# A mask moved to VectorE, a shared MLP chunk, and a reordered first stage in a five-stage transformer kernel

## What was changed

First stage: the value products (`values`) come before the transposes of the next queries; their first half takes a turn of the bank of its own ring (`long_ring`), the second one follows the transposed denominators. VectorE, no longer ScalarE, copies those denominators, and multiplies the outputs in the same sub. The norm of a finished sum (`norm_of_sum`) comes a sub later, the front of a block a sub earlier. GpSimd waits by a semaphore in place of a drain. The 71 expert numbers are packed eight to a word, three bits each, read once into nine registers, and shifted and masked there.

Local attention: the mask product is gone; `tensor_tensor_reduce` on VectorE adds the mask to the scores of one head, writes the sum to SBUF and takes its maximum; the exponentials read that sum.

Gated MLP: the last 42 gate rows and 42 value rows share one product of 128 columns (`end`, the gate from column 64), which comes first; unused rows are zero, and the second layer takes all 128 rows of that chunk.

```diff
@@ first stage
-                order += [("rT", n)]
+                order += [("rT", n), ("pv1", n)]
+                long_order += [("pv0", n)]
...
-                order += [("pv0", n), ("pv1", n)]
...
+                def done(r):
+                    r.then_inc(pool_step, 1)
+                    pool.wait_ge(pool_step, next(steps))
...
-                    for b in fronts(n + 1):
+                    for b in fronts(n + 2):
                         if b:
                             root(b)
                     if q is not None:
+                        root_of_sum(q)
                         for u in range(2 * q + 4, min(2 * q + 6, NSUBS)):
                             gather(u)
-                        root_of_sum(q)
...
+                def owner_numbers():
+                    _, words = nc.values_load_multi_w_load_instructions(
+                        owner[0:1, :], engines=[mybir.EngineType.PE], min_val=0, max_val=8 ** 8 - 1)
+                    return [(words[t // 8] >> (3 * (t % 8))) & 7 for t in range(TILES)]
...
                     if sub(n) is not None:
                         turn_rden(n)
+                        values(n)
                     for b in fronts(n)[1:2]:
                         gate(b)
                     if sub(n + 2) is not None:
                         turn_qk(n + 2)
-                    if sub(n) is not None:
-                        values(n)
...
+                    if pair(n - 1) is not None:
+                        norm_of_sum(pair(n - 1))
...
                 def outputs(u):
-                    dve.wait_ge(*ring.copied(("rT", u), 0))
+                    copy(("rT", u), rdenT[:, :, :].rearrange("p a b -> p (a b)"), ring.bank(("rT", u))[:, 0:C])
+                    dve.drain()
...
@@ local attention
-                    for b in (x, 2 + x):
-                        pe.matmul(wide[:, b, :], identb[:, :], mask[:, int(s == 0), :, :].rearrange("p a b -> p (a b)"),
-                                  start=True, stop=False)
...
-                        r = act.activation(probs[:, b, half, :], wide[:, b, half * 2 * P:(half + 1) * 2 * P], ACT.Exp,
+                        r = act.activation(probs[:, b, half, :], probs[:, b, half, :], ACT.Exp,
...
-                    if x == 0:
-                        dve.tensor_scalar(scale[:, :], rr[:, s % 2, 0, :], QK_SCALE, None, ALU.mult)
-                    for odd in range(2):
-                        dve.tensor_reduce(mx[:, heads].rearrange("p (a o) -> p o a", o=2)[:, odd, :],
-                                          wide[:, 2 * odd + x, :].rearrange("p (a k) -> p a k", a=2), AX, ALU.max)
+                    dve.tensor_scalar(scale[:, heads], rr[:, s % 2, 0, heads], QK_SCALE, None, ALU.mult)
+                    for h in range(x * H8 // 2, (x + 1) * H8 // 2):
+                        b, half = place(h)
+                        dve.tensor_tensor_reduce(probs[:, b, half, :], wide[:, b, half * 2 * P:(half + 1) * 2 * P],
+                                                 maskf[:, int(s == 0), :], 1.0, -3e38, ALU.add, ALU.max, mx[:, h:h + 1])
...
@@ gated MLP
-        for m in range(HCH):
+        turns = [full] + list(range(full))
+        order += ["end"]
+        for m in range(full):
             order += [f"g{m}", f"a{m}"]
         order += ["xT0", "xT1"] + [f"y{s}" for s in range(SUBS)]
...
+                    first_layer("end", [part[:, :, :, :].rearrange("p c t n -> p c (t n)") for part in (end_high, end_low)],
+                                slice(0, P))
+                    for m in range(full):
+                        for t in (1, 0):
+                            first_layer(place(t, m)[0], [part[:, :, t, :] for part in (w1_high, w1_low)], slice(m * P, (m + 1) * P))
```

More of the change, by code:

```diff
@@ L210, in build @@
                             [ffn[0], attention[1], ffn[1], linear] if n == 0 else [])
-            local_ffn(nc, buffers, sems("f_"), banks, wide, shared, t_in, scratch, ffn[n], mid, dst)
+            local_ffn(nc, buffers, sems("f_"), banks, wide, shared, t_in, scratch, ffn[n], n, mid, dst)
             if n == 0:
@@ L753, in values @@
                     tags = [(f"pv{o}", u) for o in range(2)]
-                    for tag in tags:
-                        pe.wait_ge(*ring.space(tag, 0))
+                    rings = (long_ring, ring)
+                    for own_ring, tag in zip(rings, tags):
+                        pe.wait_ge(*own_ring.space(tag, 0))
                     flat = v[:, u % 2, :, :].rearrange("p b c -> p (b c)")
@@ L793, in turn_hidden, with layer @@
                     mm.then_inc(ring.full(tag), 1)
[L795 to L802, removed]
+                def owner_numbers():
+                    _, words = nc.values_load_multi_w_load_instructions(
+                        owner[0:1, :], engines=[mybir.EngineType.PE], min_val=0, max_val=8 ** 8 - 1)
+                    return [(words[t // 8] >> (3 * (t % 8))) & 7 for t in range(TILES)]
+                def layer(t, k, expert):
                     tag, source = (("H", t), ("X", t)) if k == 0 else (("Y", t), ("hT", t))
@@ L823, in _ @@
                         pe.wait_ge(owner_ready, 1)
+                        expert = owner_numbers()
                         pe.wait_ge(split, PIECES)
@@ L835, in _ @@
                             if t >= 0:
-                                layer(t, 1)
+                                layer(t, 1, expert)
                     if sub(n) is not None:
@@ L929, in _ @@
                 act.wait_ge(setup_done, 1)
-                for n in range(FIRST, LAST + 2):
+                for n in range(FIRST, LAST + 3):
                     if n == MID:
@@ L963, in _ @@
                         exponentials(n + 1, 1)
-                    for b in fronts(n + 1):
+                    for b in fronts(n + 2):
                         if b:
                             front_norm(b)
-                    if pair(n) is not None:
-                        norm_of_sum(pair(n))
             @block.vector
@@ L1168, in _ @@
                 dve.memset(every[:, :], 1.0)
+                for i in range(8):
+                    dve.memset(eights[:, i:i + 1], float(8 ** i))
                 dve.tensor_copy(limits[:, :], limits_i[:, :])
@@ L1211, in _ @@
                         sum_stats(q)
-                    for b in fronts(n + 1):
+                    if sub(n + 1) is not None:
+                        maxima(n + 1, 1)
+                    if sub(n) is not None:
+                        outputs(n)
+                    for b in fronts(n + 2):
                         if b:
                             front_stats(b)
-                    if sub(n + 1) is not None:
-                        maxima(n + 1, 1)
                     for b in fronts(n)[1:2]:
@@ L1235, in local_attention @@
         sb = buffers(ctx, "d_")
-        ident, identb, neghalf = shared["ident"], shared["identb"], shared["neghalf"]
+        ident, neghalf = shared["ident"], shared["neghalf"]
         maskf = sb("maskf", [P, 2, 2 * P])
-        mask = sb("mask", [P, 2, 2, 2 * P], BF16)
         xin = sb("xin", [P, SUBS, C])
@@ L1757, in _, with local_ffn @@
                 add(NB - 1, SUBS - 1)
-def local_ffn(nc, buffers, sem, banks, wide, shared, t_in, scratch, w, src, dst):
+def local_ffn(nc, buffers, sem, banks, wide, shared, t_in, scratch, w, layer, src, dst):
     ctx = ExitStack()
@@ L1848, in body @@
                                        ALU.add).then_inc(xb_ready, 1)
-                    for m, r in enumerate(rows):
-                        if more and m == 3:
+                    for k, m in enumerate(turns):
+                        r = rows[m]
+                        if more and k == 3:
                             front(i + 1)
-                        pool.wait_ge(*ring.copied(f"a{m}", i))
-                        pool.tensor_tensor(u_low[0:r, m, :], u[0:r, m % 2, :], u_high[0:r, m, :].bitcast(F32),
+                        pool.wait_ge(*ring.copied(place(0, m)[0], i))
+                        pool.tensor_tensor(u_low[0:r, m, :], u[0:r, k % 2, :], u_high[0:r, m, :].bitcast(F32),
                                            ALU.subtract).then_inc(u_low_ready, 1)
@@ L1869, in body, with first_layer @@
                     pe.wait_ge(x_low_ready, i + 1)
[L1870 to L1873, removed]
-                                cols = slice(m * P, (m + 1) * P)
-                                mm = split_product(pe, ring.bank(tag)[:, :],
-                                                   (w1_high[:, c, t, cols], w1_low[:, c, t, cols]),
-                                                   (xT_high[:, c, :], xT_low[:, c, :]), c == 0, c == NCH - 1)
-                            mm.then_inc(ring.full(tag), 1)
+                    def first_layer(tag, weights, cols):
+                        pe.wait_ge(*ring.space(tag, i))
+                        for c in range(NCH):
+                            mm = split_product(pe, ring.bank(tag)[:, :], [part[:, c, cols] for part in weights],
```

(52 more changed lines are left out.)

101 lines of the change are left out of this document (51 added, 50 removed).

## The computation

```python
# 1. grouped attention (groups of 64 tokens, 16 heads of 16) + mixture of experts (top 2 of 8), layer norm
att = softmax(where(causal, einsum('bghqd,bghkd->bghqk', rmsnorm(q), rmsnorm(k)) * scale, -max))
x = x + einsum('bghqk,bghkd->bghqd', att, v) @ w_proj
comb = zeros.at[n, topk_i].add(topk_s)                     # gate scores of the two best experts
h = maximum(einsum('nd,edh->neh', xf, w1) + b1, 0.0)
out = einsum('ne,ned->nd', comb, einsum('neh,ehd->ned', h, w2) + b2)
# 2 and 4. local attention (8 heads of 64, window of 128 and the one before), on shifted tokens
q, k = rotary_xpos(l2norm(q) * qs, l2norm(k) * ksc)
sim = where(mask, -max, einsum('bhwid,bhwjd->bhwij', bq * 8, bk))
x = x + einsum('bhwij,bhwjd->bhwid', softmax(sim), bv) @ wo
# 3 and 5. gated MLP, on shifted, normed tokens; hidden size 682
a, g = split(layernorm(h) @ w1 + b1, 2)
x = x + (a * gelu(g)) @ w2 + b2
# 6. linear attention and an MLP of 1024, after the two layers
```

## Baseline

| | us |
|---|---|
| median of 3 runs (lowest, highest) | 2851.88 (2850.24, 2858.26) |
| profiled execution, its own time | 2857.33 |
| profiled execution, span | 2855.3 |

### One profiled run, no edit

One profiled execution on the slowest core, in us unless ns is written; L12 is line 12 of the kernel. 1 busy time (PEld: TensorE's weight loads), 2 busy tenths in 40 slices (PEclk: granted clock), 3 DMA queues, 4 the chain that ended last, 5 costly groups with the idle time before them and its releaser, 6 DMA issues. The chain is left out here.

```text
span 2855.3 us, 59523 instructions
## 1 busy us (share of the span) xinstructions
PE 2478.7 (87%) x22144; PEld 1967.1 (69%) x22208; DVE 1691.7 (59%) x3438; ACT 1300.9 (46%) x3733; POOL 951.3 (33%) x803
## 2 busy tenths in 40 slices
PE   5788887885999999699869999996997689999989
PEld 4566887553777777488747777775886467777677
DVE  4554454665777777556457777775554566666551
ACT  4577343873555556332136555653231233333322
POOL 2455001554444444234344444441433111111120
PEclk8789998987999999899989999998999789999998
DMA  6113232336000001112110001101213533333310
GB/s 227 42 62 103 90 110 73 97 92 211 27 26 26 26 28 38 38 47 63 37 34 27 26 26 35 42 15 38 66 44 75 113 74 80 79 82 75 72 45 16
DMA packets 304489, 180.22 MB, mean 63 GB/s; under 512 B 149824, under 2 KB 294296, under 8 KB 304296
## 3 DMA queue, kind: packets, MB, share of 16 engines
q1 hardware_dynamic: 298152, 160.77, 20.1%
q0 software_dynamic: 6144, 16.79, 1.9%
HBM read 108.56 MB, written 68.95 MB: 62 GB/s over the span
## 5 line engine op out<-in xcount | busy, mean ns | idle before, releaser
L1576 ACT ACTIVATE d_probs<-wide,d_nm,d_scale 128x256 f32<-128x256 f32 x512 | 283.2, 575 | 43.9 <-DVE d_nm L1670 42.2
L1372 POOL TENSOR_TENSOR d_qk<-d_rot 128x1024 f32<-128x1024 f32 x64 | 151.1, 2361 | 443.2 <-DVEq L1653 443.2
L1378 POOL TENSOR_TENSOR d_rr<-d_ss,neghalf 128x16 f32<-128x16 f32 x64 | 186.4, 2912 | 60.6 <-DVE d_ss L1659 60.0
L1918 ACT ACTIVATE f_gate<-bank,b 128x512 f32<-128x512 f32 x96 | 66.1, 688 | 288.4 <-PE bank L114 288.4
L1667 DVE TENSOR_REDUCE d_mx<-wide 128x2 f32<-128x512 f32 x256 | 164.2, 682 | 47.8 <-PE wide L1439 47.8
L112 PE MATMUL bank<-d_wqkv_high,d_xT_high 128*128 128x512 f32 x384 | 166.5, 433 | 20.8 <-DVE d_xT_low L1630 16.0
L1853 POOL TENSOR_TENSOR f_u_low<-f_u,f_u_high 128x512 fp32r<-128x512 f32 x96 | 123.6, 1288 | 140.0 <-DVE f_u L1952 139.4
L112 PE MATMUL bank<-f_xT_high,f_w_high 128*128 128x512 f32 x384 | 153.3, 399 | 5.6 <-DVE f_xT_low L1942 5.6
L887 ACT ACTIVATE a_probs<-wide,a_nm 128x64 f32<-128x64 f32 x512 | 155.2, 369 | 0.1
L114 PE MATMUL bank<-d_wqkv_high,d_xT_low 128*128 128x512 f32 x384 | 153.4, 400 | 0.0
L113 PE MATMUL bank<-d_wqkv_low,d_xT_high 128*128 128x512 f32 x384 | 152.9, 398 | 0.0
(11 more groups left out here) (276 smaller groups left out, 6789.2 us busy)
## 6 DMA issues: line engine op xcount, KB each, us to landing
s_heads<-l_f SPq DMA_DIRECT2D x32, 384.0 KB, 2.3
s_sorted_x<-a_n_xn SPq DMA_DIRECT2D x1, 9088.0 KB, 31.9
a_t_xe<-s_sorted_x SPq DMA_DIRECT2D x71, 128.0 KB, 2.2
s_sorted_y<-a_t_eo SPq DMA_DIRECT2D x71, 128.0 KB, 1.7
s_xm<-wqkv SPq DMA_DIRECT2D x16, 512.0 KB, 5.1
f_xin<-s_xm SPq DMA_DIRECT2D x32, 256.0 KB, 3.3
f_xres<-s_xm SPq DMA_DIRECT2D x16, 512.0 KB, 4.4
s_xl<-f_xout SPq DMA_DIRECT2D x16, 512.0 KB, 3.4
```

The costliest lines, as they stand in the source:

```text
L1372: pool.tensor_tensor(qk[:, :, :], rot[:, :, 0, :], rot[:, :, 1, :], ALU.add)
L1378: pool.tensor_tensor(rr[:, s % 2, :, :].rearrange("p a b -> p (a b)"), ss[:, :, :].rearrange("p a b -> p (a b)"), neghalf[:, :], ALU.pow). ...
L1576: r = act.activation(probs[:, b, half, :], wide[:, b, half * 2 * P:(half + 1) * 2 * P], ACT.Exp, bias=nm[:, h:h + 1], scale=scale[:, h:h + ...
```

## A guess before measuring

The prediction took TensorE to bound both attention stages and both MLPs, with waits in the first stage. Terms of 40, 45 and 26 us made 111 off, 2,742 us; it predicted 2,745, between 2,690 and 2,800.

## Measured

The edit saved 4.6% of the run time.

The changed kernel took 2720.86 us (median of 3; 2718.68 to 2727.06), 0.954 of the time before (95% interval 0.9507 to 0.9573): 131 us less. The profiled span went from 2855.3 to 2719.1 us.

What follows compares the result with a forecast made beforehand.

Steps and rivals of the forecast that it cites:

- 40 in the first stage: First stage: of some 90 us of TensorE waits, 40 us were expected to go, as other waits come up.
- 45 in attention: Local attention: mask products go, 55 to 84 us; new waits on VectorE's copies take some back; 45 us off.
- 26 in the MLPs: Gated MLPs: one product fewer a block, 38 us off, about 12 us back for a bank wait; net 26 off.
- Reading the numbers once: First stage: eight of nine loads of expert numbers go, of 21.1 us of waits.
- The wait for the copied queries: First stage: the value products' wait for copies of transposed queries, 32.2 us, should mostly go.
- The fronts: First stage: the earlier fronts of the blocks were to take part of 39.3 us of waits.
- The saved product: Gated MLP: twelve products of six matmuls become eleven, 6 x 0.4 us x 16 blocks, 38 us off.
- The wait for the last add: Gated MLP: the shared chunk takes the bank of the block's last output and waits for its add; about 12 us back.
- new waits on VectorE: Attention: TensorE leads VectorE by little, so waits on VectorE's copies take back some of the 55 to 84 us.
- what was reckoned: Attention: VectorE's mask additions and maxima cost it an estimated 65 us more, 1 us a sub.
- The slower ending: Fused operations of 0.9 us pace attention, register work eats the first stage's gain: near 2,890 us; slower given 0.05.

## Review

### Why the prediction was right in its direction, and what its terms missed

The forecast was 2745 us, from a sum of 111 us off (40 in the first stage, 45 in attention, 26 in the MLPs; 2851.88 less 111 is 2741, where the prediction wrote 2742). The time was 2720.86: 131 us off. By the trace the first stage gave 63.5 us, attention 31.1 and the MLPs 36.4; the untouched linear stage's 5.2 are scatter. **The main cause is that TensorE, busy for 87% of the span before, lost stalls and work. The largest pieces are the expert loop, which went from 178.8 to 145.8 us, 31 of them by reading the expert numbers once, and the drains of GpSimd, which cost 35 us when they were put back alone. The MLPs lost a product and the changes of rows in their output tiles, 2.03 us in each of 16 blocks; attention lost its mask products, 0.92 us in three subs of four.**

The direction and the range were earned by the mechanisms named. That the total came within 24 us of the forecast is in part luck: the first stage was under-priced by some 23 us, the MLPs by 10, and attention over-priced by 14; the drains, the largest exchange that the runs show, were not in the sum.

- **Reading the numbers once: right, under-priced.** The prediction priced the reads at the 21.1 us in which TensorE waited for them. With nine reads put back the loop took 177.1 us instead of 145.8, so they cost 31. Behind most of the gaps (six of nine in that run, eight of nine in the kernel before) TensorE's granted clock fell to about half, the lower of its two levels, 1.2 GHz, for some 3.4 us, and products that started 0.12 us apart started 0.21 apart; six such stretches are the missing 10 us. The shifts and masks that replace the reads cost nothing that the trace shows: the loop is 99% busy.
- **The drains: not in the sum at all.** The prediction does not name the exchange of GpSimd's drains for a semaphore. With the drains alone put back, the kernel took 2756.5 us, 0.9663 of the time before instead of 0.954: about 35 us, 17 ahead of the expert loop and 19 behind it. A drain behind issued gathers waited 1.6 to 2.8 us in the kernel before and 1.8 to 3.8 in the new order. There the query norm comes right behind it, and TensorE's value products wait for the bank that this norm empties: 44.3 us with the drains, 22.4 without. What the semaphore would give in the old order alone no run shows.
- **The order of the value products: half right.** The wait for the copied queries was to go, and ahead of the expert loop the subs did fall (with the old order put back, 10.15 us a sub for 8.8 and 17 us in all). Behind the loop the old order was 10 us faster, 189.0 for 198.7 us: in the new one the value products wait there 10.6 us for the query norm. So the reordering as a whole gives nothing that the time shows (2728.46 us without it, ratio 0.9541 for 0.954).
- **The fronts and the later norm.** With the fronts a sub later the expert loop began 8 us later in the trace, less than the 27.7 us of waits for the normed input that came back, as a part of these had only become waits for copies of the transposed input (17.7 us, 0.8 with the fronts put back). In the time the 8 us are not clear of noise (2731.23 us, ratio 0.9576). The later norm of the sum gives nothing measurable with the semaphores in place (2728.39 us without it, ratio 0.9547). By the time, the parts put back one by one (26 us for the reads, 35 for the drains, 10 for the fronts) add to some 70 us where the stage gave 63.5, so they are not independent; the wait for the query norm, which the new order adds and the drains double, is one reason.
- **The MLP: near in total, wrong in its terms.** The saved product was priced at 6 recorded lengths of 0.4 us, 38 us in all. In the timeline such products start 0.227 us apart, so it is worth 16 x 6 x 0.227 = 22 us. What made up for it was not foreseen: the last chunk used 42 rows, and each change between 42 and 128 rows held TensorE up by about 0.1 us twice. With 42 rows put back a block took 26.86 us instead of 25.63: 20 us over 16 blocks, and 18 by the ratio. The Trainium skill, TensorEngine Tiling (Array Packing), Tiling Modes, says that a change of tiling mode drains TensorE. Whether going from 128 to 42 rows is such a change no run shows; the longer starts, 0.21 for 0.12 us, would agree with it. The wait for the last add was foreseen and came, 0.53 us a block (7.4 us), smaller than the 12 reckoned. Per block: 1.36 and 1.23 off, 0.53 on, is 2.06, and the blocks went from 27.67 to 25.64 us, 2.03 off.
- **Attention: right mechanism, gain over-sized, reason partly wrong.** From the last product ahead of the scores to the first score, in both halves of a sub together, TensorE took 1.47 us with the mask products and 0.53 without: they were worth 0.94 us a sub, 60 us in all, where the prediction counted 55 to 84. In three subs of four the time fell by 0.92 us, from 14.4 to 13.5. The prediction held new waits on VectorE to be what takes back the rest. VectorE's work did grow by about what was reckoned, 27.1 us in the first layer, 0.85 us a sub, but it is not what paces: a kernel without any mask was no faster in the first layer (509.8 us for 508.8) and 505.4 us for 509.5 in the second. The gain was lost in the sub that opens a block, 17.39 to 17.56 us, and in the last subs of the two layers, which took 2.7 and 1.7 us more. In the opening sub TensorE waits for a chain over VectorE, GpSimd and ScalarE, and removed products beside it give nothing. Putting the awaited copy first on ScalarE took the opening sub to 15.75 us, but the following subs got longer by as much (58.2 us for four subs, 58.0 without); only the last subs of each layer gained, some 5 us. What paces such a block is open.
- **The slower ending.** It needed 0.9 us for each fused add and maximum; that took 0.42 us and 0.08 for the maximum's read, overlapped, so that they started 0.34 us apart. The shifts and masks of registers, which were to eat the first stage's gain in that ending, left the expert loop 99% busy.

### What to carry to other kernels

Price an in-order TensorE stream by the distance of its starts, not by recorded lengths, and price a stall with what the clock does behind it: nine stalls of 2.2 to 2.9 us cost 31 us, not 21. Look at what an engine has in flight before a drain; here a semaphore on the one instruction that matters was worth 35 us, the reordering around it nothing that the time shows. Filling a ragged chunk with zeros to full height can pay: TensorE's products of 42 and of 128 rows both started 0.12 us apart, and the changes between them were what cost. A stage that is paced by one engine in most subs may be paced by a chain over the others in the one that opens a block.

### What the runs showed of the hardware

- GpSimd's drain behind issued indirect gathers took 1.6 to 2.8 us in the kernel before and up to 3.8 with the drains put back; with a wait on a semaphore from the same engine instead, the two instructions behind the gathers started 0.28 us apart, 0.53 at most.
- TensorE's granted clock fell to 0.52 in the products that followed a gap of 2.31 us, after 0.7 us of products at full rate, and came back within 3.5 us. In the run with nine reads three gaps of nearly that length (2.25, 2.22 and 2.25 us) had no slow stretch behind them, six of 2.19 to 2.94 us had one.
- A change from 128 to 42 rows, and one back, each stretched two starts from 0.12 to about 0.21 us, full clock granted.
- A product of 128x4 elements on VectorE, with both inputs in SBUF, took 0.16 us alone and up to 1.0 beside GpSimd's product of 128x512, ending within 0.02 us of it, in all 62 cases of the changed kernel. The Trainium skill, SBUF — State Buffer, Who interferes with whom, says that a VectorE instruction with two SBUF inputs contends with a GpSimd instruction that reads SBUF; the ends at 836.05 and 836.04 us agree with that.
- The fused add and maximum of 128x256 from PSUM and SBUF took 0.42 us, its read of the maximum 0.08, and they started every 0.34 us.
